# A ring of PSUM buffers in the softmax projections, another end of the second experts, their second weights fetched between the tiles

### What does this kernel compute?

```python
x = x + conv0(group_norm(x)); x = x + conv1(group_norm(x))      # (16, 128, 28, 28)
t = to_tokens(x)                                                  # (16, 784, 128)
t = t + softmax_attention(ln(t), Wq, Wk, Wv, Wo)                  # 8 heads of 16
t = t + gelu_experts(ln(t))                                       # top 1 of 8
t = t + dilated_attention(ln(t))                                  # 16 heads of 8

def ln(v):
    return (v - mean(v, -1)) / sqrt(var(v, -1) + 1e-5)

def second_experts(x):                       # the last addition: t = t + second_experts(t)
    top_vals, top_idx = top_k(x @ gate_weight.T, 2)               # 16 experts
    routing_w = softmax(top_vals)
    h = silu(einsum('td,efd->tef', x, w1))
    h_mean = (sum of h over the tokens sent to e) / max(counts, 1)
    y_mean = einsum('ef,edf->ed', h_mean, w2)
    return einsum('tk,tkd->td', routing_w, y_mean[top_idx])
```

### Which lines change?

In the softmax projections four PSUM tiles of two banks are used in turn (centred, spread rows, Q, K, V of one image after another, five steps an image) where there were four with fixed users. The centring is multiplied into the three weight matrices once (w_centred), so that the normed image is R times the spread rows, and xc is gone; ScalarE squares straight from PSUM. The variance stands in the unused end of the centred tile. The spreading products are four, with 64 rows each, where there were five with 128. TensorE centres two images ahead. The loops are written out, and part of the loads is issued by ScalarE.

In the second experts w2 has its own buffer, loaded in 32 halves between the x loads: seven in the first turn of eight tiles, one in each of the 25 looped turns. The sums have the column of ones as the weights (32 columns wide) and the accumulators of 512 columns as what moves, in four groups of columns; 16 small products turn them, one operation divides them and puts them on the diagonal of mean, which is zeroed at the start of the stage. 64 products with mean go to four groups of columns, and one more product (comb) adds the four parts and puts the result at partitions 0, 32, 64 and 96. The routing weights lie at the same four places, four images each, in four loads, and finish takes each image's product from its own 32 rows. Its loops are written out.

```diff
-        xc = m.sb("xc", [P, S])
...
-        pc = m.ps("centred", [P, 2 * BANK])
-        pr = m.ps("rstd_rows", [P, 2 * BANK])
-        pqk = [m.ps(f"qk{t}", [P, 2 * BANK]) for t in two]
...
+        pt = [m.ps(f"pt{b}", [P, 2 * BANK]) for b in range(4)]
...
+        def tile(i):
+            return pt[i % 4]
+        def centred_tile(n):
+            return tile(5 * n - 3 if n else 0)
+        def rows_tile(n):
+            return tile(5 * n + 1)
+        def q_tile(n):
+            return tile(5 * n + 3)
+        def k_tile(n):
+            return tile(5 * n + 4)
+        def v_tile(n):
+            return tile(5 * n + 5)
...
+                def centre(n):
+                    product(center[:], R[:, n, :], centred_tile(n)).then_inc(s_c, 1)
+                def variance(n):
                     pe.wait_ge(s_sq, n + 1)
                     for r in range(4):
+                        ins = nc.tensor.matmul(var_of(centred_tile(n))[32 * r:32 * r + 32, :], var_w[:], sq[:, r * BLK:(r + 1) * BLK], start=True, stop=True)
                     ins.then_inc(s_var, 1)
+                def rows(n):
                     pe.wait_ge(s_rin, n + 1)
+                    for r in (0, 2, 1, 3):
+                        row = slice(64 * (r // 2), 64 * (r // 2) + 64)
+                        at = BANK * (r // 2) + BLK * (r % 2)
+                        ins = nc.tensor.matmul(rows_tile(n)[:, at:at + BLK], spread[row, r, :], rin[row, :], start=True, stop=True)
+                    ins.then_inc(s_sp, 1)
+                pe.wait_ge(s_norm, 48)
+                centre(0)
+                pe.wait_ge(s_w, 48)
+                for t in range(3):
+                    ins = nc.tensor.matmul(q_tile(0)[:, t * P:(t + 1) * P], center[:], w[:, t, :], start=True, stop=True)
+                ins.then_inc(s_wc, 1)
+                variance(0)
+                centre(1)
+                rows(0)
+                pe.wait_ge(s_wcc, 1)
+                for n in range(B):
+                    j = n % 2
+                    pe.wait_ge(s_xn, n + 1)
+                    if n > 0:
+                        pe.wait_ge(s_rk, n)
+                    product(wc[:, 0, :], xn[j], q_tile(n)).then_inc(s_q, 1)
+                    if n + 1 < B:
+                        variance(n + 1)
+                    if n > 0:
+                        pe.wait_ge(s_vl, n)
+                    product(wc[:, 1, :], xn[j], k_tile(n)).then_inc(s_k, 1)
+                    for c in range(FULL):
+                        nc.tensor.matmul(v_tile(n)[:, c * P:(c + 1) * P], xn[j][:, c * P:(c + 1) * P], wc[:, 2, :], start=True, stop=True)
+                    for r in range(4):
+                        ins = nc.tensor.matmul(v_tile(n)[32 * r:32 * r + 32, FULL * P:(FULL + 1) * P], xn[j][:, S - 32:S], wc[:, 2, :], start=True, stop=True)
                     ins.then_inc(s_v, 1)
+                    if n + 1 < B:
+                        rows(n + 1)
+                    if n + 2 < B:
+                        pe.wait_ge(s_rq, n + 1)
+                        centre(n + 2)
...
+                def square(n):
+                    act.wait_ge(s_c, n + 1)
+                    nc.scalar.activation(sq[:], centred_tile(n)[:, 0:S], ACT.Square).then_inc(s_sq, 1)
+                def root(n):
+                    if n > 0:
+                        act.wait_ge(s_rin, n)
+                    nc.scalar.activation(std[:], var_of(centred_tile(n)), ACT.Sqrt, bias=eps[:]).then_inc(s_std, 1)
+                square(0)
+                root(0)
+                square(1)
+                for n in range(B):
+                    j = n % 2
+                    act.wait_ge(s_q, n + 1)
+                    if n >= 2:
+                        act.wait_ge(s_stored[j], STORED * (n // 2))
+                    nc.scalar.activation(piece[j][0][:, 0, :], q_tile(n)[:, 0:S], ACT.Copy).then_inc(s_p0, 1)
+                    if n + 1 < B:
+                        root(n + 1)
+                    act.wait_ge(s_k, n + 1)
+                    nc.scalar.activation(piece[j][1][:, 0, :], k_tile(n)[:, 0:S], ACT.Copy).then_inc(s_p0, 1)
+                    act.wait_ge(s_rq, n + 1)
+                    nc.scalar.activation(piece[j][0][:, 1, :], rest[j][0][:], ACT.Copy).then_inc(s_p1, 1)
+                    act.wait_ge(s_v, n + 1)
+                    nc.scalar.activation(v[j][:, 0:FULL, :, 0:A_DIM], v_tile(n)[:, 0:FULL * P].rearrange("k (c h d) -> k c h d", c=FULL, d=A_DIM), ACT.Copy).then_inc(s_va, 1)
+                    act.wait_ge(s_rk, n + 1)
+                    nc.scalar.activation(piece[j][1][:, 1, :], rest[j][1][:], ACT.Copy).then_inc(s_p1, 1)
+                    if n + 2 < B:
+                        square(n + 2)
...
+                def inverse(n):
                     dve.wait_ge(s_std, n + 1)
                     nc.vector.reciprocal(rin[:], std[:]).then_inc(s_rin, 1)
+                def normed(n):
+                    dve.wait_ge(s_sp, n + 1)
+                    if n >= 2:
+                        dve.wait_ge(s_v, n - 1)
+                    nc.vector.tensor_tensor(halves(xn[n % 2][:]), halves(R[:, n, :]), banks(rows_tile(n)), ALU.mult).then_inc(s_xn, 1)
+                inverse(0)
+                dve.wait_ge(s_wc, 1)
+                nc.vector.tensor_copy(wc[:, :, :].rearrange("p t o -> p (t o)"), q_tile(0)[:, 0:3 * P]).then_inc(s_wcc, 1)
+                normed(0)
...
+                for n in range(B):
+                    j = n % 2
+                    dve.wait_ge(s_p0, 2 * n + 1)
+                    if n >= 2:
+                        dve.wait_ge(s_p2, 2 * n - 3)
+                    nc.vector.tensor_tensor(rest[j][0][:], q_tile(n)[:, 0:S], piece[j][0][:, 0, :], ALU.subtract).then_inc(s_rq, 1)
+                    if n + 1 < B:
+                        inverse(n + 1)
+                    dve.wait_ge(s_p0, 2 * n + 2)
+                    if n >= 2:
+                        dve.wait_ge(s_p2, 2 * n - 2)
+                    nc.vector.tensor_tensor(rest[j][1][:], k_tile(n)[:, 0:S], piece[j][1][:, 0, :], ALU.subtract).then_inc(s_rk, 1)
+                    if n + 1 < B:
+                        normed(n + 1)
+                    dve.wait_ge(s_va, n + 1)
+                    if n >= 2:
+                        dve.wait_ge(s_stored[j], STORED * (n // 2))
...
     with ExitStack() as stack:
         m = Mem(nc, stack, "silu")
         two = range(2)
-        w2 = w1[:, :, :].rearrange("p e (c d) -> p e c d", c=4)
+        w2 = m.sb("w2", [P, E, 4, P])
...
-        only = m.sb("only", [P, E, E])
-        onesc = m.sb("onesc", [P, 1])
+        comb = m.sb("comb", [P, P])
+        row_pick = m.sb("row_pick", [P, 4])
+        onesc = m.sb("onesc", [P, 32])
...
-        scaled = m.sb("scaled", [P, E, E])
-        sums = m.sb("sums", [P, E, 4])
-        mean = m.sb("mean", [P, E, 4, E])
+        sums = m.sb("sums", [P, 4, FF])
+        mean = m.sb("mean", [P, 4, E * 33])
+        quarters = m.sb("quarters", [P, P])
...
-        psum_ = m.ps("psums", [P, BANK])
-        pm = m.ps("pm", [P, BANK])
+        psum_ = [m.ps(f"psums{n}", [P, BANK]) for n in range(4)]
...
+        s_sumc = [m.sem(f"sums_copied{n}") for n in two]
...
             @block.sync
             def _(sp):
                 sp.dma_start(ident[:], a["ident"]).then_inc(s_w, 16)
-                sp.dma_start(only[:], a["only"].broadcast_to([P, E * E]).rearrange("p (a b) -> p a b", a=E)).then_inc(s_w, 16)
+                sp.dma_start(comb[:], a["comb"]).then_inc(s_w, 16)
+                sp.dma_start(row_pick[:], a["row_pick"]).then_inc(s_w, 16)
+                halves = w2[:, :, :, :].rearrange("p e (g c) d -> p (e g) c d", g=2)
+                halves_d = a["L3_w2"].rearrange("e (g c f) d -> (e g) c f d", g=2, c=2)
+                NH = 2 * E
+                turns = (NT - UNROLL - AHEAD) // UNROLL
+                early_halves = NH - turns
                 def tile(t):
                     move_tiles(sp, ex, t, table, xs, x, s_x, s_px)
+                    if t.lo < early_halves:
+                        sp.dma_start(halves[:, t.lo], halves_d[t.lo].rearrange("c f d -> f c d")).then_inc(s_w2, 16)
+                    elif t.lo == UNROLL:
+                        h = t.fours // 2 + early_halves - 1
+                        sp.dma_start(halves[:, bass.ds(h, 1)].rearrange("p o c d -> p (o c) d"), halves_d[bass.ds(h, 1)].rearrange("o c f d -> f (o c) d")).then_inc(s_w2, 16)
                 first_tiles(sp, ex, table, xs, x, s_x)
                 run_tiles(sp, NT, tile)
-                sp.dma_start(gates_t[:], gates_d).then_inc(s_gates, 16)
-                sp.wait_ge(s_ph, NT)
-                for e in range(E):
-                    sp.dma_start(w2[:, e], a["L3_w2"][e].rearrange("(c f) d -> f c d", c=4)).then_inc(s_w2, 16)
-                sp.wait_ge(s_gates, 16)
+                for r in range(4):
+                    sp.dma_start(gates_t[32 * r:32 * r + E, :, :], gates_d[:, :, :].rearrange("e (i r) s -> r e i s", r=4)[r]).then_inc(s_gates, 16)
```

(144 more changed lines are left out.)

165 lines of the change are left out of this document (34 added, 131 removed).

### What did one profiled run look like?

The page is one execution under the profiler, slowest core; times in us unless marked ns, Lnnn a source line. Parts: engine busy times, 40 slices in busy tenths (PEclk is TensorE's granted clock), DMA queues, the critical chain, the costliest instruction groups (busy, mean ns, idle before and its releaser), DMA issues. The chain is left out here.

```text
span 3270.0 us, 64262 instructions
## 1 busy us (share of the span) xinstructions
PE 2786.8 (85%) x21148; PEld 1535.5 (47%) x21149; DVE 2116.2 (65%) x3960; ACT 1555.8 (48%) x3276; POOL 1036.6 (32%) x1355
## 2 busy tenths in 40 slices
PE   8978699999999999999399699588888788749998
PEld 4545134433333344333399577355555555413345
DVE  6745677777777777873322266677777777557762
ACT  2235266666666666667155333444544444324440
POOL 0023111222222322222333586245655655620000
PEclk9989699999999999999799899798898888769995
DMA  2024622223222322220322234333333322031132
GB/s 85 1 99 178 135 37 45 42 43 59 42 42 49 51 49 42 43 44 6 99 61 60 65 122 136 98 57 58 61 62 60 62 59 59 24 118 52 53 85 98
DMA packets 208762, 215.87 MB, mean 66 GB/s; under 512 B 32832, under 2 KB 184704, under 8 KB 208512
## 3 DMA queue, kind: packets, MB, share of 16 engines
q1 hardware_dynamic: 180768, 175.54, 23.4%
q0 software_dynamic: 14336, 25.72, 2.9%
q10 hardware_dynamic: 13424, 11.47, 1.2%
HBM read 129.29 MB, written 81.90 MB: 65 GB/s over the span
## 5 line engine op out<-in xcount | busy, mean ns | idle before, releaser
L1586 ACT ACTIVATE attn_exps<-attn_sbank 128x392 f32<-128x392 f32 x1600 | 704.7, 503 | 461.9 <-PE attn_sbank L1503 457.1
L1631 DVE TENSOR_REDUCE attn_mx<-attn_rot 128x1 f32<-128x784 f32 x768 | 722.0, 967 | 185.3 <-PE attn_rot L1516 182.4
L2360 ACT ACTIVATE dil_exps<-dil_sbank 128x512 f32<-128x512 f32 x512 | 289.2, 597 | 360.6 <-PE dil_sbank L2258 357.0
L1516 PE MATMUL attn_rot<-attn_k,attn_q 96*128 96x392 bf16 x1536 | 401.2, 344 | 67.9 <-DVE attn_mx L1631 39.4
L1503 PE MATMUL attn_sbank<-attn_q,attn_k 99*128 99x392 bf16 x1536 | 449.7, 333 | 10.9 <-ACT attn_exps L1586 9.7
L2416 DVE TENSOR_REDUCE dil_mx<-dil_rot 128x4 f32<-128x1024 f32 x256 | 307.3, 1218 | 70.2 <-PE dil_rot L2268 68.0
L1543 PE MATMUL attn_acc<-attn_exps,attn_v 128*32 128x392 f32 x3584 | 348.3, 500 | 0.0
L1503 PEld LDWEIGHTS attn_sbank<-attn_q,attn_k 99*128 99x128 bf16 x1536 | 148.6, 98 | 268.5 <-ACT attn_exps L1586 134.8
L2734 PE MATMUL silu_ph<-silu_route_w,silu_xT 128*128 x424 | 237.6, 645 | 16.7 <-issue 11.9
L1516 PEld LDWEIGHTS attn_rot<-attn_k,attn_q 96*128 96x128 bf16 x1536 | 117.2, 98 | 274.4 <-DVE attn_mx L1631 178.7
L2268 PE MATMUL dil_rot<-dil_k,dil_q 96*128 96x256 bf16 x1024 | 174.1, 299 | 79.7 <-DVE dil_mx L2416 49.1
(11 more groups left out here) (379 smaller groups left out, 4680.2 us busy)
## 6 DMA issues: line engine op xcount, KB each, us to landing
attn_q<-q_pieces SPq DMA_DIRECT2D x192, 98.0 KB, 3.4
attn_k<-k_pieces SPq DMA_DIRECT2D x192, 98.0 KB, 4.6
silu_x<-silu_rows SPq DMA_DIRECT2D x212, 64.0 KB
dil_q<-dil_q_pieces SPq DMA_DIRECT2D x192, 66.0 KB
dil_k<-dil_k_pieces SPq DMA_DIRECT2D x192, 66.0 KB
q_pieces<-qkv_piece SPq DMA_DIRECT2D x16, 588.0 KB, 3.1
k_pieces<-qkv_piece SPq DMA_DIRECT2D x16, 588.0 KB, 3.2
v_rows<-qkv_v SPq DMA_DIRECT2D x16, 476.0 KB, 3.8
```

What stands on the lines that cost most here:

```text
L1516: ins = nc.tensor.matmul(rot[b][:, hf, 0:HS], q[nxt.side][g][0:QROWS, j, c * P:(c + 1) * P], k_[nxt.side][g][0:QROWS, j, cols], start=True ...
L1586: nc.scalar.activation(e_[:, n % NP, :], sbank[(n + t.side) % 3][:, 0:HS], ACT.Exp, scale=A_DIM ** -0.5).then_inc(s_ex, 1)
L1631: nc.vector.tensor_reduce(into, rot[b][:, :, 0:HS], AX.XY, ALU.max).then_inc(s_free, 1)
L2360: nc.scalar.activation(e_[:, k % NP, :], sbank[k % 3][:], ACT.Exp, scale=D_DIM ** -0.5).then_inc(s_ex, 1)
```

### How fast was the old version?

| what | value |
|---|---|
| median of 3 runs | 3283.76 us (3273.75 to 3286.78) |
| profiled execution: its own time, its span | 3271.72 us, 3270.0 us |
| busy share of the span: TensorE, VectorE, ScalarE, GpSimd | 85%, 65%, 48%, 32% |
| softmax projections, from their first load to the next stage's | 178.99 to 351.00 us |
| in 195 to 330 us: TensorE, VectorE, ScalarE, GpSimd busy | 120.92, 77.33, 75.36, 46.35 of 135 us |
| there, an image's four products: variance, 10 spreading passes, 12 and 8 of V | 0.54, 1.71, 1.50 and 0.42 us |
| second experts: stage starts, first product of a tile, last sum starts | 2903.29, 2912.43, 3176.30 us |
| x loads from 3080.74 on | 73 in 89.52 us |
| granted clock, share of full: 195 to 330, 3172 to 3185, 3185 to 3205, 3230 to 3270 us | 1.00, 0.75, 0.50, 0.50 |

### What was expected?

TensorE was taken to bound the projections and finish. Projections 22, start -2, loop -4, behind the tiles 22 and finish 17 sum to 55 us saved from 3283.8: 3229 us, 3202 to 3256 in 8 of 10 cases.

### What happened to the run time?

The edit saved 1.6% of the run time.

The changed kernel takes 3227.6 us (median of 4 runs, 3225.5 to 3235.6), the kernel before 3282.7 us (median of 4). The ratio is 0.984, with an interval of 0.981 to 0.987: 1.6% faster.

A forecast was written before the change was run, and what follows sets the result against it.

The forecast's parts named there:

- Projections: Softmax projections: no TensorE pauses for buffers, no qkv_xc copy, earlier first product; about 8.1 us of products an image, 22 us saved.
- Attention stages: Code between the softmax projections and the second experts: not among the three stretches predicted to change, so no term.
- Tile loop: Second experts' loop: SyncE needs 1.1 us a load against a tile's 1.24 us; 32 weight pieces cost about 4 us.
- Start of the second experts: Before the first copy of x: zeroing mean's 2112 more elements after the accumulator adds 2 us.
- Behind the tiles: After the second experts' last tile: wide, transposing and narrow products take 5, 5, 8 us plus 3 hand-overs; 22 us saved.
- Finish: Last stage: four row groups overlap neighbouring images, from 2.6 to about 1.4 us each; 17 us saved, allowing for failed overlap.
- The forecast for the slower side: SyncE sets the tile loop (48 us), row groups don't overlap, projections gain nothing: about 3310 us; slower given 0.01.

### Why the prediction came out right, and which terms were not

The forecast was 3229 us (3202 to 3256), measured were 3227.6 us. The direction and the mechanisms held: TensorE sets the projections, the wide sums and column groups shorten the end, row groups shorten finish, and the added loads burden SyncE. But that the total is this close is luck: three gains were 25 us larger than forecast in all, and the tile loop's loss was 23 us larger, with the unchanged attention stages taking some more. The 55 us saved come from three places: the projections, whose products now follow one another without a pause, are 34 us shorter, the sums and the product behind the tiles 29 us, and finish 23 us; the tile loop gives 27 us back, because the added loads go on a queue that has no slack.

**Projections, forecast 22 us saved, measured 34 us.** This is the largest single cause of the gain: with the new projections alone the kernel took 3250.5 us, 0.992 of before. The sum had set 8.1 us for an image's products, for an interval of 9.45 us, and taken off something for hand-overs. The interval is 7.37 us. Part of the difference is how the products were added: a wide product is recorded with 1.48 to 1.58 us, but the next one starts 1.42 us behind it, so the recorded times overlap. The products follow each other without a pause (TensorE busy in 105.0 of 105 us, 120.9 of 135 before), and the four 64-row spreading products, which run side by side, take 0.94 us. Over 128 rows they took 1.59 us and the interval was 7.83 us. From first to last normed image it is 110.5 us for 139.4 (28.9 saved), from the first load to the first normed image 12.0 for 16.2, and the end 1.3 us shorter. Of the 2.1 us of an interval about 1.0 is TensorE's former pauses and 0.5 the row halves. No run takes the ring of buffers, the copy and the centred weights apart.

**Attention stages, forecast nothing, measured 13.5 us given back.** Their code is the same. From the attention's first product to the second experts' first transpose the kernel before took 2542.6 us, and the kernels with the new projections 2544.9 to 2559.1 us. With the projections alone it was 2552.0, so the loss doesn't come from the later changes. The clock goes with part of it: in the dilated attention TensorE was granted 1.2 GHz for 163.2 of 712.7 us before and 180.7 of 720.0 us after, and in the run with small loads in the pieces' place, where it was 162.8 us, that stretch took 712.3. Over the whole stretch the time at 1.2 GHz was 429.8 us before and 459.8 us after; in the fastest kernel, with the same new projections, it was 428.6 us and the stretch took 2544.9. What shifts the clock's changes, and what makes the softmax attention 1 to 5 us longer than 1127.1 us in each of these profiles, stays open. Much of the 13.5 us may be chance: the profiled execution before was 11 us faster than that kernel's median. By medians the change saved 55 us where the profiles show 45, and the projections alone saved 28 us where their profiles show 22. If that chance lies in these stages, only some 3 us are really given back in either kernel (an estimate; there is one profile of the kernel before).

**Tile loop, forecast 4 us lost, measured 27 us.** The step that failed was to take SyncE's 1.1 us a load, read where the code is straight, as its cost in the loop, so that 0.1 us a tile seemed to be left. In the loop SyncE has no slack: the 1.24 us taken for the tile's own time were SyncE's time for one x load (57 in 69.66 us), and in all of the loop before it waited for TensorE only 4.1 us. A piece costs it 0.7 us a turn beside the x loads (10.93 us for 8 x 1.28). With the same pieces issued by ScalarE's queue the loop fell from 290.9 to 271.5 us and the kernel to 3203 us; with a 512-byte load in their place on SyncE it was 297.6 us; with five loads ahead for three it stayed at 292.4. So 19 of the 27 us are issue time on that one queue. Of the other 8 us, 7 come neither from the pieces nor from the other changes in the second experts: with the new projections alone and the old second experts the loop took 270.8 us for 263.9, and an x load 1.28 us for 1.24. The extra time stands at the same places of every turn of SyncE's loop (one interval 1.63 us for 1.54, another 1.32 for 1.17), so it looks like a property of the program and not of one execution, but why the same source code issues more slowly there stays open. The Trainium skill says in "DMA: Bandwidth & Descriptors", "Rules for kernel authors", that spreading loads over the issuing engines brings no bandwidth and only saves sequencer issue time; the runs agree on the issue time, which here was the whole price of the pieces (290.9 us for 271.5); none of them tests bandwidth. No run leaves the second weights behind the last tile together with the new sums. In the kernel before their transfers ran there until about 3194 us (the DMA share was 1.08 in 3188 to 3194 us and 0.01 behind it), 18 us after the first sum, and the new sums and turning need 8. So by estimate the pieces in the loop save 10 us of waiting and, on SyncE's queue, cost 19.

**Start of the second experts, forecast 2 us lost, measured 2.3 us.** Zeroing mean took 1.82 us on VectorE, ahead of the first copy of x.

**Behind the tiles, forecast 22 us saved, measured 29 us.** Set were 5, 5 and 8 us and 3 us of hand-overs for the sums, the turning products and the product with the second weights; measured were 3.6, 4.0 and 6.5 us, and 2.6 us between them, where sums and product had taken 25.4 and 17.0 us. The clock is at most a part of that: it was 1.00 under the wide sums and 0.50 in most of the one-column sums, but in the first 6 us of those, at 0.72, 37 of the 128 passes ran, which makes 21 us for all (an estimate); and the product ran at 0.59 for 0.80 before. No run takes the wide form and the column groups apart.

**Finish, forecast 17 us saved, measured 23 us.** Part had been set aside for an overlap that fails. It didn't: with all images taken from one row group finish took 47.6 us, with four 25.0 us, at a granted clock of 0.51 (also 0.51 before). TensorE fell to 2.7 us for four images, below VectorE's 3.6, so VectorE now sets 1.01 us an image. The Trainium skill's "TensorE: Matmul & The Clock Gate", "Measured speedup vs the span model", gives 3.07 times for four row tiles of 512 columns; here four images in a row, 4 x 2.61 us, became 2.7 us, 3.9 times with 392 float32 columns at the lower clock, so the measurement goes beyond the page.

The forecast for the slower side supposed that SyncE sets the loop. That was true, but it cost 27 us, not 48, and the other gains that it needed to fail did not fail.

### What carries over to other kernels?

Before a load is put between others, look at whether its queue ever waits: a queue that never does has no slack, and each issue costs the loop its full time, whatever it carries; another engine's queue took it for nothing here. But a load that the loop itself waits for must not stand behind work of the same tile on that engine. With the pieces on ScalarE's queue, none in the first tiles, and the zeroing shared with GpSimd, this kernel took 3195.1 us, 0.974 of before. Small products that use few rows are worth placing in different row groups (47.6 us for 25.0 in finish), until the engine that reads their results sets the pace; for column groups no run shows the gain alone.

### What did the runs show that was not expected?

The tile loop of the second experts became 7 us slower when only the projections, an earlier stage, were changed (270.8 us for 263.9, one profile each).

A load of 512 bytes cost SyncE's loop more (11.18 us a turn) than one of 128 KB (10.93 us). The record shows only 0.59 and 0.40 us for the issue itself; from the last x load to the next one stand about 2.0 us with a piece between and 2.2 us with the small load, for 1.28 without.

Moving half of the x loads behind ScalarE's silu lengthened the tile loop from 272.9 to 561.8 us, though TensorE was busy in only 375 of 540 us and granted 0.72 of its clock there: the lead of three tiles is gone as soon as one load in two is bound to the tile's own result.
